# Block table, W2's split and two heads' scores change place around slot 2

## The edit

The block table is made on GpSimd right after the last query part of batch 2, ahead of slot 0's loop, in place of slot 1's tail. Scores, exponentials and causal masks of batch 1's heads 0 and 1 (heads 16 and 17 in the count over batches) move from the first two steps of slot 2 to slot 1's tail. W2's rounding was four ScalarE casts among the steps of slot 2 and is one cast in slot 1's tail; its rest was eight GpSimd subtractions in slot 2 and is one in slot 1's tail, ahead of the inverse deviation of batch 0's third normalisation.

```diff
             query_low(2)
 
-            def W2_rest(m):
+            block_rows()
+
+            def causal(u):
+                pool.wait_ge(exp_done, u + 1)
+                diagonal = prob[:, u % NPROB, :].rearrange("p (a q) -> p a q", q=P)[:, 0:3:2, :]
+                where(diagonal, [[0, TB], [1, P]], 0, -1, ALU.is_ge, 0.0).then_inc(prob_done, 1)
+
+            def W2_rest():
                 pool.wait_ge(in_W2, 16)
-                pool.wait_ge(W2_high, m // 2 + 1)
-                nc.gpsimd.tensor_tensor(W2_l[:, m, :], raw_w[:, D * m:D * (m + 1)], W2_h[:, m, :].bitcast(F32), ALU.subtract).then_inc(W2_low, 1)
+                pool.wait_ge(W2_high, 1)
+                nc.gpsimd.tensor_tensor(W2_l[:].rearrange("p m n -> p (m n)"), raw_w,
+                                        W2_h[:].rearrange("p m n -> p (m n)").bitcast(F32), ALU.subtract).then_inc(W2_low, 1)
...
-                    if 1 <= s <= B and 0 <= output_step(s, i) < H:
-                        u = H * (s - 1) + output_step(s, i)
-
-                        pool.wait_ge(exp_done, u + 1)
-                        diagonal = prob[:, u % NPROB, :].rearrange("p (a q) -> p a q", q=P)[:, 0:3:2, :]
-                        where(diagonal, [[0, TB], [1, P]], 0, -1, ALU.is_ge, 0.0).then_inc(prob_done, 1)
-                    if s == 2 and 2 <= i < 2 + M1:
-                        W2_rest(i - 2)
+                    if 1 <= s <= B and 0 <= output_step(s, i) < H and not (s == 2 and i < 2):
+                        causal(H * (s - 1) + output_step(s, i))
                 if s == 1:
                     query_low(3)
-                    block_rows()
+                    causal(H)
+                    causal(H + 1)
+                    W2_rest()
                     inverse_std(3, 0)
...
-            def second_weights(n):
-
-                if n == 0:
-                    act.wait_ge(in_W2, 16)
-                    act.wait_ge(down_ps, B)
-                nc.scalar.copy(W2_h[:, 2 * n:2 * n + 2, :].rearrange("p m n -> p (m n)"), raw_w[:, 2 * D * n:2 * D * (n + 1)]).then_inc(W2_high, 1)
+            def second_weights():
+
+                act.wait_ge(in_W2, 16)
+                act.wait_ge(down_ps, B)
+                nc.scalar.copy(W2_h[:].rearrange("p m n -> p (m n)"), raw_w).then_inc(W2_high, 1)
...
-                    if s == 2 and i in (1, 3, 5, 7):
-                        second_weights(i // 2)
...
                 if s == 1:
                     query_middle(3)
+                    probabilities(H)
+                    probabilities(H + 1)
+                    second_weights()
                     for i in range(4):
                         query_copy(3, i)
...
-                    if outs and 0 <= output_step(s, i) < H and output_step(s, i) % 2 == 0:
+                    if outs and 0 <= output_step(s, i) < H and output_step(s, i) % 2 == 0 and not (s == 2 and i == 0):
                         scores(s - 1, output_step(s, i))
                         scores(s - 1, output_step(s, i) + 1)
...
                 if blocks:
                     drop_transposes(s - 2)
+                if s == 1:
+                    scores(1, 0)
+                    scores(1, 1)
                 if outs:
                     values(4 * (s - 1) + 3)
```

More of the change, by code:

```diff
@@ L674, in _, with probabilities @@
             query_copy(1, 3)
-            def second_weights(n):
-                if n == 0:
-                    act.wait_ge(in_W2, 16)
-                    act.wait_ge(down_ps, B)
-                nc.scalar.copy(W2_h[:, 2 * n:2 * n + 2, :].rearrange("p m n -> p (m n)"), raw_w[:, 2 * D * n:2 * D * (n + 1)]).then_inc(W2_high, 1)
+            def second_weights():
+                act.wait_ge(in_W2, 16)
+                act.wait_ge(down_ps, B)
+                nc.scalar.copy(W2_h[:].rearrange("p m n -> p (m n)"), raw_w).then_inc(W2_high, 1)
+            def probabilities(u):
+                act.wait_ge(score_ps, u + 1)
+                if u >= NPROB:
+                    act.wait_ge(pv_ps, (u - NPROB) // 4 + 1)
+                nc.scalar.activation(prob[:, u % NPROB, :], PS[:, 3 + u % 2, 0:S + P], ACT.Exp, scale=ATT_SCALE).then_inc(exp_done, 1)
             for s in range(SLOTS):
@@ L688, in _ @@
                         query_copy(2, COPIES2.index(i))
[L689 to L694, removed]
+                    if 1 <= s <= B and 0 <= output_step(s, i) < H and not (s == 2 and i < 2):
+                        probabilities(H * (s - 1) + output_step(s, i))
                     if 2 <= s <= B + 1 and block_step(s, i) == 1:
                         ln_apply(x3, 3, s - 2).then_inc(w_done, 1)
-                    if s == 2 and i in (1, 3, 5, 7):
-                        second_weights(i // 2)
                 if 2 <= s <= B:
@@ L1432, in _ @@
                 if s == 3:
-                    pe.wait_ge(W2_low, M1)
+                    pe.wait_ge(W2_low, 1)
                 for i in range(STEPS):
```

## What the kernel has to compute

```python
x = x + jnp.tanh(g_xattn[0]) * _L0_xattn_ref(_layernorm(x, axis=-1), ctx_2048, mask_Bx1xS2_ff0)
x = x + jnp.tanh(g_ffn[0]) * _L0_ffn_ref(_layernorm(x, axis=-1), ...)
x = x + jnp.tanh(g_xattn[1]) * _L1_xattn_ref(_layernorm(x, axis=-1), ctx_2048, ctx_2048)
x = x + jnp.tanh(g_ffn[1]) * _L1_ffn_ref(_layernorm(x, axis=-1), L1_ffn_Wr, L1_ffn_br, L1_ffn_W1, L1_ffn_W2)

# _L1_xattn_ref: for each batch and head
scores = einsum('bhqd,bhkd->bhqk', q, k) * SCALE      # causal
p = softmax(scores); out = p @ v

# _L1_ffn_ref
prob = softmax(xf @ Wr.T + br); _, idx = top_k(prob, 4)       # 4 of 16 blocks of 64 hidden features
h = gelu(einsum('nf,ibf->nib', xf, W1b), approximate=False) * mask[:, :, None]
y = einsum('nib,fib->nf', h, W2b)
```

## The kernel as it stood

| | |
|---|---|
| time, median of 3 (lowest to highest) | 217.21 us (213.45 to 218.18) |
| the profiled execution's own time | 214.55 us |
| its span in the profile | 212.8 us |
| TensorE busy | 168.2 us, 79% |
| VectorE busy | 143.8 us, 68% |
| ScalarE busy | 121.0 us, 57% |
| GpSimd busy | 99.1 us, 47% |
| the chain that ended last, by engine | PE 45%, DVE 28%, ACT 9%, issue 7%, POOL 5%, DMA 3% |
| mean granted clock of TensorE | 0.973 |

### One profiled run, no edit

One profiled execution on the slowest core, in us unless ns is written; L12 is line 12 of the kernel. 1 busy time (PEld: TensorE's weight loads), 2 busy tenths in 40 slices (PEclk: granted clock), 3 DMA queues, 4 the chain that ended last, 5 costly groups with the idle time before them and its releaser, 6 DMA issues.

```text
span 212.8 us, 4751 instructions
## 1 busy us (share of the span) xinstructions
PE 168.2 (79%) x1764; PEld 128.9 (61%) x1765; DVE 143.8 (68%) x405; ACT 121.0 (57%) x210; POOL 99.1 (47%) x176
## 2 busy tenths in 40 slices
PE   0049557877999778896778789699996999978994
PEld 0037345554676355654546349588795787968993
DVE  4988999776498887872769686578475343855312
ACT  2599954765965986875983603663636545320220
POOL 7861013102649365467489405753257533650451
PEclk9999987999999999999999599999999999999998
DMA  6787999323000000500000000000100000000001
GB/s 180 215 288 226 121 106 112 42 60 145 3 0 2 5 0 3 202 0 8 0 0 3 5 3 0 2 2 3 32 25 0 3 25 25 3 0 25 31 0 49
DMA packets 6207, 10.39 MB, mean 49 GB/s; under 512 B 1670, under 2 KB 5158, under 8 KB 5801
## 3 DMA queue, kind: packets, MB, share of 16 engines
q1 hardware_dynamic: 5033, 9.04, 18.7%
q10 hardware_dynamic: 1088, 1.05, 1.6%
q0 software_dynamic: 64, 0.00, 0.1%
HBM read 6.75 MB, written 1.05 MB: 37 GB/s over the span
## 4 chain that ended last, share of the span: by engine, by line
PE 45%; DVE 28%; ACT 9%; issue 7%; POOL 5%; DMA 3%; SPq 1%; POOLq 0%; DVEq 0%; ACTq 0%
PE PS L1406 7%; PE PS L1399 5%; PE PS L1338 5%; DVE negm L937 4%; PE PS L1237 4%; PE PS L1324 3%; PE PS L1300 3%; DVE bn L738 2%; PE PS L1303 2%; PE PS L1264 2%; DMA x<-in_x 2%; DVE g_h L1029 2%; ACT xn L532 2%; DVE xb L967 2%; PE PS L1372 2%
## 5 line engine op out<-in xcount | busy, mean ns | idle before, releaser
L694 ACT ACTIVATE prob<-PS 128x384 f32<-128x384 f32 x64 | 28.1, 492 | 20.1 <-PE PS L1325 19.7
L515 POOL TENSOR_TENSOR g_l<-cx,g_h 128x256 fp32r<-128x256 f32 x32 | 23.6, 745 | 33.7 <-DVE g_h L1029 33.7
L937 DVE TENSOR_REDUCE negm<-PS 128x2 f32<-128x512 f32 (+1 forms) x48 | 31.9, 687 | 10.3 <-PE PS L1303 9.4
L397 POOL TENSOR_SCALAR_AFFINE_SELECT prob<-prob 128x256 f32<-128x256 f32 x64 | 25.3, 410 | 24.1 <-ACT prob L694 24.1
L711 ACT ACTIVATE cx<-PS 128x256 f32<-128x256 f32 x32 | 12.3, 385 | 38.1 <-PE PS L1399 27.1
L425 POOL TENSOR_TENSOR rstd<-vare,half_neg 128x2 f32<-128x2 f32 x16 | 11.2, 699 | 23.4 <-DVE vare L734 23.3
L1406 PE MATMUL PS<-W_h,g_h 128*128 128x256 f32 x64 | 19.9, 311 | 2.6 <-ACT cx L711 2.4
L1029 DVE CAST g_h<-cx 128x256 fp32r<-128x256 f32 x32 | 11.0, 350 | 14.7 <-ACT cx L711 14.4
L1300 PE MATMUL PS<-caus_b,ident_b 128*128 128x256 bf16 (+1 forms) x48 | 15.3, 319 | 4.8 <-DVE negm L937 3.7
L1399 PE MATMUL PS<-wT_h,W_h 128*128 128x256 f32 x64 | 17.9, 280 | 0.0
L1399 PE MATMUL PS<-wT_h,W_l 128*128 128x256 f32 x64 | 17.9, 280 | 0.0
(11 more groups left out here) (204 smaller groups left out, 475.6 us busy)
## 6 DMA issues: line engine op xcount, KB each, us to landing
swT_s<-in_swT SPq DMA_DIRECT2D x1, 2048.0 KB, 7.9
kst<-prob SPq DMA_DIRECT2D x4, 512.0 KB, 14.3
x<-in_W1T SPq DMA_DIRECT2D x1, 1024.0 KB, 4.8
x<-in_W2T SPq DMA_DIRECT2D x1, 1024.0 KB, 4.9
out<-x SPq DMA_DIRECT2D x8, 128.0 KB, 1.8
x<-in_x ACTq DMA_DIRECT2D x2, 256.0 KB, 4.5
x<-in_x SPq DMA_DIRECT2D x2, 256.0 KB, 4.1
cx<-in_ctx SPq DMA_DIRECT2D x2, 256.0 KB, 6.4
```

The costliest lines, as they stand in the source:

```text
L397: return nc.gpsimd.affine_select(out=ap, in_=ap, pattern=pattern, base=base, channel_multiplier=mul, compare_op=op, fill=fill)
L515: nc.gpsimd.tensor_tensor(g_l[:, m, :], gT[:, n % 2, :], g_h[:, m, :].bitcast(F32), ALU.subtract).then_inc(g_low, 1)
L694: nc.scalar.activation(prob[:, u % NPROB, :], PS[:, 3 + u % 2, 0:S + P], ACT.Exp, scale=ATT_SCALE).then_inc(exp_done, 1)
L937: nc.vector.tensor_reduce(to, PS[:, n % 2, :].rearrange("p (h k) -> p h k", k=keys), AX.X, ALU.max, negate=True).then_inc(max_done, 1)
```

## Forecast, written ahead of the run

The prediction looked to slot 2's chain of row scores, VectorE maxima and copies, and to VectorE's waits for GpSimd. Tail +2.9 and slot 2 -2.7 summed to +0.2 us: 217.2 us, range 213.5 to 219.5.

## Measured

The kernel now needs 0.91% more time.

The changed kernel takes 216.89 us at the median of 12 runs (216.58 to 218.64), beside 216.75 us for the kernel before in the same rounds (213.45 to 218.18). The ratio is 1.0091 with a 95% interval of 1.0051 to 1.0130: slower by 0.9%. The ratio leaves out disturbed runs, those over 1.5% above the fastest of their kernel, and as the kernel before spreads over 4.7 us, this takes away its upper runs. Over all 12 runs each, the medians are 0.1 us apart and the means 1.1 us (217.12 against 216.07): six of the twelve runs of the kernel before are quicker than any of the changed one.

A forecast was written before the change was run, and what follows sets the result against it.

The forecast's parts named there:

- a gain of about the same size in slot 2: Slot 2, work removed: shorter cast at L943, quicker followers and shorter PE waits for masks, together -2.7 us.
- VectorE waits until the running GpSimd instruction ends: Slot 2's cast at L943 (2.23 us against 0.18) and the tail's residual at L967 (1.12 against 0.48) read so.
- The residual's wait costs 2.9 us: Slot 1's tail: residual ready at 102.6 waits for W2's rest, ends near 107.1; next division starts later, +2.9 us.
- The later query copies hide in that wait: Tail: query copies come 1.2 us later, but hide in the residual's wait and add nothing.
- The cast at the end of slot 2's row maxima and its followers give back 2.4 us: Slot 2, L943: with W2's rest gone, the cast falls from 2.23 to 0.2 us, its followers cost 0.35 less.
- The waits for masks in slot 2 give back 0.3 us: Slot 2: PE's waits for GpSimd masks shrink by about 0.3 us.
- The clock is left at zero: TensorE, granted 0.57 of its clock from 116 to 124: moving gaps may give or cost 1 to 3 us, uncounted.
- The balance +2.9 - 2.7: Whole sum: the tail's residual wait, +2.9 us, against slot 2's savings, -2.7 us, giving +0.2 us.
- The block table fits into an idle stretch of GpSimd: Ahead of slot 1's first mask: the block table fits into GpSimd's idle 4.17 us.

## Afterwards

### Why the prediction was right or wrong

**Outcome.** Forecast was no change, 217.2 us. The median came out at 216.89 us, but the comparison with the kernel before is 1.0091 (1.0051 to 1.0130), slower by 0.9%.

**Main cause.** W2's rest (GpSimd's subtraction of the rounded W2 from W2) became one GpSimd instruction of 4.51 us just ahead of the first residual of slot 1's tail. VectorE's residual, with two inputs in SBUF, waited for its end: 3.88 us instead of 0.5. With the same subtraction in the same place cut into eight instructions, which together take longer (5.89 us), the residuals took 0.78 and 0.90 us and the ratio to the kernel before fell from 1.0091 to 0.9985 (0.9943 to 1.0026): the whole measured loss is gone. With W2's split put back into slot 2 and the rest of the change kept, the ratio was 0.9952; with W2's split alone moved, 1.0066. Leaving the subtraction out of the changed kernel gave 0.9946. This wait was forecast, and so was a gain of about the same size in slot 2; what the forecast lacked is a term for TensorE's clock.

The Trainium skill, SBUF — State Buffer, section "Who interferes with whom", states this wait: VectorE and GpSimd share a port pair that is an "exclusive lock", and a VectorE instruction with two SBUF inputs contends with a GpSimd instruction that reads SBUF. The trace agrees: the residual ended 0.29 us after the subtraction, and the product that has one of its inputs in PSUM took 0.42 us beside it.

**Step by step.** The work around slot 2 is measured in three stages: the first from slot 1's first exponential to the inverse deviation in slot 1's tail, the second from there to the cast at the end of slot 2's row maxima, the third from there to the first product with the block table. The three together are called the stretch.

- *VectorE waits until the running GpSimd instruction ends.* Right for the residual, as just told. Wrong for the cast of slot 2: in the kernel before it took 2.23 us, through the ends of four GpSimd instructions, and with W2's split put back into slot 2 it took 0.20 us beside a mask.
- *The residual's wait costs 2.9 us.* Right in kind, too large in size: the first stage took 22.87 us against 20.55, +2.3. The subtraction took 4.51 us and not 4.7, began 0.2 us earlier than reckoned (measured from the first exponential), and 0.3 us of the residual were left behind it, not 0.5.
- *The later query copies hide in that wait.* Not seen apart in the changed kernel. With the subtraction left out, the residual no longer waited and the first stage still took 21.02 us, 0.5 more than before, while with the whole of W2's split back in slot 2 it took 20.55. So a part of that size becomes visible only when the wait is gone.
- *The cast at the end of slot 2's row maxima and its followers give back 2.4 us.* Right: from the cast's start to the next copy, behind its three followers, took 118.72 - 115.54 = 3.18 us before and 121.60 - 120.83 = 0.77 after. The reason was half right. The cast was short without W2's rest in slot 2 (0.18 us in the kernel before without it), but it also depends on the instant: with the rest in slot 2 and the other moves kept, the cast took 0.20 us.
- *The waits for masks in slot 2 give back 0.3 us.* Borne out in size, though the waits were not measured one by one: without W2's rest in slot 2 the kernel before needed 8.37 us for the second stage instead of 8.66.
- *The clock is left at zero.* This is the step that failed. The balance +2.9 - 2.7 holds for a TensorE whose slow stretch stays where it is. It moved: before, TensorE was at 0.5 (1.2 GHz) from 116.2 to 122.9, in the third stage; after, from 111.6 to 118.4, in the second. Windows around the two, the first of the kernel before, the second of the changed one, with the granted clock (0.52 in both) as the third number from the end:

```profile
116.07:123.20 7.13, 5.75 (x41) 3.17 (x40) 5.40 (x19) 3.23 (x6) 3.24 (x8) 0.52 0.01 3
```

```profile
111.44:118.53 7.09, 6.86 (x43) 4.17 (x44) 3.79 (x7) 3.01 (x7) 2.58 (x9) 0.52 0.00 0
```

The second stage took 10.05 us, and 8.37 at full clock in the kernel before with the subtraction left out: 1.7 us lost. The same kernel with only W2's split moved shows the same difference, 10.06 us at a clock of 0.58. The third stage gained 3.12 us, 0.7 more than the cast and its followers. So the clock cost an estimated 1.0 us net, and without it the change would have been a small gain inside the stretch: 2.3 - 2.4 - 0.3 = -0.4 us, where the measured sum is +0.6. The low clock lay in the second stage in every profiled kernel in which W2's split, or the block table and the two heads, or all of them had moved; either move alone was enough. Which instruction decides it, no run isolates.
- *The block table fits into an idle stretch of GpSimd.* Right: it ran from 83.97 to 87.25, and slot 1's first mask began at 88.46, 1.21 us later.

**What stays open.** The stretch explains +0.6 us of about 2 us (0.9%). In the two profiled runs 1.6 us more lie ahead of the first exponential, where the kernels differ in nothing until GpSimd's block table at 83.97. They are the clock again: about 0.7 us arose near 40 us, where the first low stretch came at 36.5 to 39.9 in the changed kernel and at 30.8 to 34.8 in the kernel before, and 0.9 us at a low stretch from 77 to 80.9, which the profile of before does not show. The second came and went over the experiments: it is in five of the eight profiled runs, the kernel before without W2's rest among them, and not in the one with W2's rest cut in eight. The first low stretch began between 35.7 and 37 in four of the eight and between 30.8 and 31.8 in the others. As each kernel was profiled once, no run here shows whether this is chance or comes with the change. Over many runs the picture is this: in the rounds of the experiments four runs of the kernel before whose mean clock was 0.966 took 215.55 to 216.19 us, and in the first rounds five of the changed one at 0.965 to 0.966 took 216.58 to 216.91, about 0.8 us more. The kernel before also has quick runs, eight of 38 at 214.27 to 214.74 us with a clock of 0.973 to 0.984; the mean clock alone does not make them, as six runs at 0.976 took 215.92 to 216.45. The changed kernel had no run above 0.966 and none under 216.58 us. Why it has lost the quick runs, no run here shows.

### What to carry to other kernels

Before GpSimd instructions are merged to save their fixed costs, look at what VectorE does beside them: a VectorE instruction with two SBUF inputs waits for the whole of one, so a 4.5 us instruction is a 4.5 us wall where eight of 0.74 us cost 0.3 to 0.4 us each time. Put a long one where VectorE has no such instruction and GpSimd has no masks to deliver (no run here found such a place; behind the residuals it delayed the masks and took 219.36 us), or keep it cut. And when a change moves waits of TensorE, the slow stretch of its clock may move with them, into a stage where TensorE sets the pace: give it a term of the sum of its own, here an estimated 1 us, more than the net of all other terms.

### What the runs showed of the hardware

- A VectorE cast of 128x32 elements waited through the ends of four GpSimd instructions in the kernel before (115.54 to 117.77, while GpSimd had instructions of 0.41 and 0.74 us in a row), yet a residual got in behind a single GpSimd instruction wherever one waited (0.78 us beside eight of them). And the same cast took 0.20 us beside one of GpSimd's masks with W2's split put back into slot 2. What decides it was not isolated.
- TensorE's clock fell at 111.6 in the changed kernel, right after the wait of 3.43 us. It also fell at 116.2 in the kernel before, with no wait over 0.4 us in the 4 us ahead (3.32 us busy from 112.1 to 116.1). The Trainium skill, TensorE: Matmul & The Clock Gate, Part 1, says that a hardware monitor sets the clock by how busy TensorE has been; the first of these agrees, the second shows that the idle time just ahead of a fall does not tell it alone.
- At the low clock, the sixteen value products took 1.51 us (at 113.80 in the changed kernel) and 0.86 at the high one (at 119.29).
